# Second piece of the first edge sum: the parts of the next sort placed between later turns of the pair loop

## What was changed

Only the list of turns for the piece k = 1 changes; the number of parts, their order and their work stay. For k = 1 the parts of the sort stood after turns 3, 5, 8, 10, 12, 15, 17, 19, 22 and 24, and the parts of the table after 26, 29 and 31. They now stand after turns 10, 12, 13, 15, 17, 19, 20, 22, 24 and 26, and 27, 29 and 31. The first entry of every list is set back to 1. The other pieces have the same turns as before.

```diff
-        CUTS = [[1 + (INC[k] // U0 - 1) * 4 * w // (5 * EXTRAS) for w in range(EXTRAS + 1)] + [INC[k] // U0]
-                for k in range(len(sizes))]
+        LATER = [k == 1 for k in range(len(sizes))]
+        CUTS = [[1 + (INC[k] // U0 - 1) * (LATER[k] * EXTRAS + (4 - LATER[k]) * w) // (5 * EXTRAS)
+                 for w in range(EXTRAS + 1)] + [INC[k] // U0] for k in range(len(sizes))]
+        for cuts in CUTS:
+            cuts[0] = 1
```

## The computation

```python
loops = arange(N)
row = concatenate([src, loops]); col = concatenate([dst, loops])     # 400,000 edges + 12,500 loops
deg = segment_sum(ones_like(col), col, N)
norm = rsqrt(max(deg, 1))[row] * rsqrt(max(deg, 1))[col]             # 0 where deg is 0
xl = x @ W + b
x = layernorm(x + segment_sum(norm[:, None] * xl[col], row, N))      # layer one
x = layernorm(x + gat(x, src, dst, ...))                             # layer two
```

## The kernel as it stood

| | before |
|---|---|
| median of three runs | 8661.24 us |
| the profiled execution's own time | 8651.45 us |
| its span | 8649.7 us |
| GpSimd (POOL) busy | 6261.2 us (72%) |
| VectorE (DVE) busy | 5246.2 us (61%) |
| TensorE (PE) matmul busy | 4669.6 us (54%) |
| ScalarE (ACT) busy | 1116.1 us (13%) |
| first and last gather of layer one | 281.9 us and 4262.7 us |
| mean granted TensorE clock | 0.583 |

### Its profile

One profiled execution on the slowest core, in us unless ns is written; L12 is line 12 of the kernel. 1 busy time (PEld: TensorE's weight loads), 2 busy tenths in 40 slices (PEclk: granted clock), 3 DMA queues, 4 the chain that ended last, 5 costly groups with the idle time before them and its releaser, 6 DMA issues. The chain is left out here.

```text
span 8649.7 us, 116258 instructions
## 1 busy us (share of the span) xinstructions
PE 4669.6 (54%) x15968; PEld 3511.5 (41%) x15969; DVE 5246.2 (61%) x18949; ACT 1116.1 (13%) x3716; POOL 6261.2 (72%) x6561
## 2 busy tenths in 40 slices
PE   2174565664655654676644465465464564564555
PEld 1053454443444343454422344344343453443444
DVE  4877668567568567664554465455464564564568
ACT  1000000000000000000011231221221321311314
POOL 4576777777777777777567777777777777777774
PEclk9566766566666566665555555555555555555555
DMA  3121222222222222222142222222222222222222
GB/s 116 46 56 43 53 55 52 53 55 52 52 55 52 53 53 52 53 53 53 38 103 56 55 55 56 55 55 56 55 55 56 55 55 56 55 55 56 55 68 71
DMA packets 329424, 491.75 MB, mean 57 GB/s; under 512 B 113469, under 2 KB 225422, under 8 KB 328826
## 3 DMA queue, kind: packets, MB, share of 16 engines
q0 software_dynamic: 206400, 419.72, 20.8%
q1 hardware_dynamic: 83368, 49.02, 2.1%
q10 hardware_dynamic: 39314, 19.61, 0.8%
HBM read 456.73 MB, written 31.19 MB: 56 GB/s over the span
## 5 line engine op out<-in xcount | busy, mean ns | idle before, releaser
L632 POOL DMA_INDIRECT ring<-yt,gidx x3125 | 2990.9, 957 | 1046.6 <-issue 432.4
L1482 POOL DMA_INDIRECT ring<-hx,gidx x3125 | 2956.8, 946 | 955.1 <-issue 735.6
L1000 PE MATMUL ps_m<-ring,oh 128*128 x7808 | 2191.2, 424 | 1373.8 <-DVE oh L892 912.7
L1000 PEld LDWEIGHTS ps_m<-ring,oh 128*128 128x128 f32 x7808 | 1662.0, 272 | 1907.9 <-issue 1842.1
L1666 PE MATMUL ps_a<-ring,oh 128*128 x6444 | 1985.7, 486 | 367.3 <-DVE oh L1919 204.4
L1666 PEld LDWEIGHTS ps_a<-ring,oh 128*128 128x128 f32 x6444 | 1581.4, 306 | 771.6 <-issue 595.2
L892 DVE TENSOR_SCALAR oh<-iota_row,dloc 128x128 f32<-128x128 f32 x3904 | 1170.8, 300 | 614.5 <-issue 548.1
L899 DVE TENSOR_TENSOR y<-y,ps_m 128x128 f32 x3904 | 1120.8, 287 | 613.6 <-PE ps_m L1000 516.6
L1926 DVE SCALAR_TENSOR_TENSOR acc<-acc,fade,ps_a 128x130 f32 x3152 | 1102.2, 350 | 150.1 <-PE ps_a L1666 20.4
L1919 DVE TENSOR_SCALAR oh<-iota_row,dloc 128x128 f32<-128x128 f32 x3222 | 996.9, 309 | 273.3 <-PE ps_a L1666 219.2
L1541 ACT ACTIVATE ring<-ring,wcol 128x129 f32<-128x129 f32 x3125 | 918.4, 390 | 0.8
(11 more groups left out here) (284 smaller groups left out, 2129.0 us busy)
## 6 DMA issues: line engine op xcount, KB each, us to landing
ring<-yt,gidx POOLq DMA_INDIRECT x3125
ring<-hx,gidx POOLq DMA_INDIRECT x3125
xs<-in_x SPq DMA_DIRECT2D x48, 256.0 KB
hx<-hxs ACTq DMA_DIRECT2D x25, 260.0 KB
ring<-hx SPq DMA_DIRECT2D x25, 260.0 KB, 3.3
yt<-y SPq DMA_DIRECT2D x25, 256.0 KB, 2.6
x_dram<-x ACTq DMA_DIRECT2D x25, 256.0 KB
ring<-x_dram SPq DMA_DIRECT2D x25, 256.0 KB, 5.7
```

Of the source, the lines that this page charges most:

```text
L632: pool.indirect_dma_start(ring[:, c % RING0, :], None, yt, bass.IndirectOffsetOnAxis(gidx[:, k % 2, at:at + 1], 0)).then_inc(s_get[c % LAN ...
L1000: pe.matmul(ps_a[u % BUF0][:, :], oh[:, u % BUF0, :], ring[:, bass.ds(slot, 1), :].rearrange("p o f -> p (o f)"), start=True, stop=True).t ...
L1482: pool.indirect_dma_start(ring[:, (c + OFF) % RING, :], None, hx, bass.IndirectOffsetOnAxis(gidx[:, t % 2, r:r + 1], 0)).then_inc(s_gath[c ...
```

## On the chip

New time over old: 0.9959, so close to no change.

The changed kernel takes 8628.21 us (median of six runs, 8616.18 to 8631.5) against 8662.11 us for the kernel before (six runs, 8658.11 to 8665.19): 33.9 us less, a ratio of 0.9959 with a 95% interval of 0.9949 to 0.997. The two profiled executions differ by 8651.45 - 8616.18 = 35.3 us. The kernel before does not take the same time everywhere: 8662.11 us in these runs, 8652.76 us on the chip of the first four experiments and 8662.61 us on that of the last two.

What follows compares the result with a forecast made beforehand. Layer one was taken as bound by GpSimd's gathers, 1.25 us each; 38.8 us of queue stops go and 11 us return in the third piece, so 28 us stay: 8633 us, range 8620 to 8655 us.

Steps and rivals of the forecast that it cites:

- 38.8 us of lost queue time: Layer one, second piece: gather queue loses 11.3 + 17.2 us, 6.6 us and some 3.7 us waiting for pairs.
- 11 us come back as new stops in the third piece: Third piece: the queue stops 9 us at pair 98 and perhaps 2 us at the next part.
- the 102nd: Second piece: at 687 us the queue wants the first column needing 98 + 4 = 102 pairs, done near 716 us.
- The two parts were taken as 25 and 20 us: Second piece, kernel before: two sort parts of 25 and 20 us stand before the 102 pairs wanted.
- five margins of 5 us or more: Second piece, changed: parts end at 735, 777, 809, 854, 888 us; queue needs pairs at 760, 800, 820, 860, 900 us.
- 0.65 us for every pair: Second piece: a pair takes about 0.65 us (587 ns VectorE work), so pair 102 is done near 670 us.
- The new index list: After the change it comes near 1040 us and is wanted at 1082 us.
- the third piece started as before: VectorE has as much work in the second piece, so the third piece still starts near 1229 us.
- pair 98 of it: Third piece, changed: comes at about 1331 us, while the queue would want it at 1322 us.
- the queue wanted this pair at 1361 us there: Third piece, kernel before: the queue wanted pair 98 at 1361 us.
- all that follows shifts with the queue: From 1560 us on pairs run at the columns' pace, and all that follows shifts; 28 us stay.
- The other side, slower by renewed stops in the second and third pieces: Packed parts make pairs fall further behind, queue stops over 45 us, kernel ends at 8675 us; chance of slower 0.05.

Runs made afterwards that it cites:

- the first four experiments: Kernel before: three sort parts after turn 8, 1.0003; later turns in third piece alone, 0.9999; ring of 208, 0.9977. Changed kernel: first two parts put back, 0.999.
- the last two: Changed kernel with a ring of 176 columns in place of 192, 8646.55 us, 0.9981; with 208 columns, 8625.86 us, 0.9956.

## Looking back

### Why the prediction was right in its result, and where its steps missed

**What was foretold.** The forecast was 8633 us, 28 us less than before, with 8620 to 8655 us as the range: 38.8 us of lost queue time go, and 11 us come back as new stops in the third piece. Measured were 8628.2 us, 33.9 us less.

**The main cause.** In layer one GpSimd issues 3125 gathers in a row into a ring of 192 columns, and they set the pace of the layer. A place in the ring comes free when the pairs of its column are done, and a pair needs VectorE, which also does the parts of the next sort. In the kernel before, this queue stopped three times for matmuls, all in the second piece, for 28.5, 4.0 and 6.5 us beyond the usual gap, 39.0 us in all, since the ring of 192 columns was full while VectorE was sorting for the next piece in place of working off pairs. With the parts of the sort from turn 10 on, 1.2 us are left. The 37.8 us between are the source of the gain: the idle time ahead of the gathers fell from 1046.6 to 1008.8 us. Three runs show that it is this and not the move as such. The kernel before with a ring of 208 columns and no part moved had 19.4 us of stops and was 19.3 us faster. The same later turns in the third piece alone, where the queue never stopped, changed nothing (ratio 0.9999, 0.999 to 1.0009). In the changed kernel with its first two parts put back behind turns 3 and 5, the stops were 30.2 us and the kernel was only 7.6 us faster than the one before.

**That the 38.8 us of lost queue time in the second piece go: right.** 39.0 us by the timeline, of which 37.8 us went. The reason given for the largest stop (a pair behind two parts of the sort) is right, though the pair is not the 102nd: the first column of the piece waits for pair 98, which was done at 716.5 us, and the gather started at 717.2 us, before pair 102 was done at 718.6 us. The two parts were taken as 25 and 20 us. They kept VectorE for 19.5 and 19.7 us, each with 3.3 us of idle time behind it, so the sum is right. But moving just those parts would not have helped: in the kernel before with the first three parts all after turn 8, the 28.8 us stop became one of 33.6 us and the kernel was no faster (1.0003, 0.9993 to 1.0013). What the queue loses in total is set by the point at which the pairs are furthest behind it, here the first pair behind the fourth part, done at 808 us. Every stop ahead of that point is only an advance on it. The change helps as it puts five turns more ahead of the fourth part, so that in the changed kernel the first pair behind it (pair 241) is done at 869.6 us, and the queue asks for it at 868.8 us.

**That five margins of 5 us or more are left after the change: wrong at the fourth part, and by a little at the fifth.** The forecast took 0.65 us for every pair. That is the pace of the third piece (10.4 us per turn of 16 pairs, from 1328.57 to 1339.01 us). In the second piece a turn takes 12.5 us, or 0.78 us per pair: 8.5 us of work and some 4 us of idle time of VectorE ahead of it. So the first part began at 721 us, where the forecast's sum has about 710 us, and pair 102 was done at 679 us and not at 670 us (still ahead of the queue, which asked at 691 us). At the fourth part the sum had an end at 854 us and a queue that asks at 860 us. The pair behind it was done at 869.6 us and asked for at 868.8 us, seen as the one stop of 1.46 us. At the other four parts the margins were 20.8, 18.3, 5.3 and 3.8 us, where the sum had 25, 23, 11 and 12 us. That the miss cost no more has an element of luck: the queue came 9 us later than forecast too, by its own mean step (see the next point). The new index list came at 1041 us (1040 us foretold), 53 us ahead of the gather that needed it.

**That the third piece takes back 11 us: wrong, it took back nothing.** This is the term that makes the forecast too slow. Its one side was right: the third piece started as before, since VectorE had the same work, and pair 98 of it was done at 1330.3 us (1331 us foretold). In the windows of the changed kernel, the first 1330 us hold 1924 matmul records of `ring`, which is 240 + 624 + 98 pairs of two records, and 827 gathers:

```profile
0.00:1330.00 1330.00, 502.96 (x1924) 399.84 (x1924) 0.00 (x0) 0.00 (x0) 796.62 (x827) 0.69 0.23 62
```

The other side was mis-sized. The queue asks for that pair ahead of its 833rd gather, which in the timeline is the last of these rows (the first is the 828th):

```profile
1330.35 0.95 POOL L635 DMA_INDIRECT ring<-yt,gidx  x1 [0.30 <-PE ps_m L1003]
1331.60 0.94 POOL L635 DMA_INDIRECT ring<-yt,gidx  x1 [0.30 <-PE ps_m L1003]
1332.85 0.94 POOL L635 DMA_INDIRECT ring<-yt,gidx  x1 [0.30 <-DMA ring<-yt,gidx]
1334.10 0.94 POOL L635 DMA_INDIRECT ring<-yt,gidx  x1 [0.30 <-issue]
1335.34 0.95 POOL L635 DMA_INDIRECT ring<-yt,gidx  x1 [0.30 <-PE ps_m L1003]
1336.60 0.94 POOL L635 DMA_INDIRECT ring<-yt,gidx  x1 [0.30 <-issue]
```

It asked at 1336.3 us and not at 1322 us. The forecast counted 832 steps of 1.25 us, the median gather and its gap. The mean step was (1336.60 - 280.5 - 1.2) / 832 = 1.268 us, since some gathers take up to 1.37 us where the median is 0.944 us. 0.018 us on a step make 15 us over 832 of them, more than the stop that was forecast. Pair 98 was there 6.0 us ahead of the queue, and the least margin of the piece, at pair 161 behind the fourth part, was 4.8 us. So the 11 us stayed saved.

The trace of the kernel before already held the answer. The forecast said that the queue wanted this pair at 1361 us there. Its 833rd gather is this row, 14 us later:

```profile
1375.02 0.97 POOL L632 DMA_INDIRECT ring<-yt,gidx  x1 [0.30 <-issue]
```

Less the 39 us of stops, that gives 1336 us, which is when the queue asked after the change.

**That all that follows shifts with the queue: right.** From the last gather of layer one to the end there are 4387.0 us before and 4387.5 us after.

**The other side, slower by renewed stops in the second and third pieces: it did not come.** With the ring at 176 columns in the changed kernel, some 20 us less room (16 steps of the queue), the second piece had 22.1 us of stops again and the kernel was 16.1 us and not 33.9 us faster than the one before. Even then the third piece had none, since the delay of the second covered it: the queue asked for its pair 98 at 1336.8 us there, as late as with 192 columns.

### What to carry to other kernels

Where one queue paces a stage and another engine frees its buffers, compare the two along the whole stage: the stops add up to the greatest lag of the freeing side behind the undisturbed queue. To take away the cause of one stop need not gain the length of that stop, and moving a foreign task helps only as far as it lowers that greatest lag. Before a filler is moved, ask whether the queue stops there at all; a cheap test of such a theory is some more room in the ring, which here gave back 16 columns x 1.26 us, and at most the stops.

For a race between two engines over hundreds of steps take the mean step measured over the stretch (idle time between turns and slow outliers in it), not the median of one instruction, and take it from the stretch in question: 16 pairs took 12.5 us in one piece and 10.4 us in the next. Where the trace of the kernel before has the event itself, read it there.

### What the runs showed of the hardware that was not expected

In the second piece VectorE is idle for some 4 us ahead of each turn of 16 pairs. In its timeline in the changed kernel, the first instruction of one turn, the last of the same, and the first of the next:

```profile
699.80 0.33 DVE L895 TENSOR_SCALAR oh<-iota_row,dloc 128x128 f32<-128x128 f32 x1 [3.96 <-issue]
...
707.96 0.29 DVE L902 TENSOR_TENSOR y<-y,ps_m 128x128 f32 x1
712.20 0.45 DVE L895 TENSOR_SCALAR oh<-iota_row,dloc 128x128 f32<-128x128 f32 x1 [3.96 <-issue]
```

The 16 pairs take 8.5 us and the gap 4 us, and VectorE waits in it for nothing that the profile shows. From 596 to 1230 us, about the second piece, these waits come to 149.3 us in 39 waits before, and 148.2 us in 42 after, so the change did not touch them.

The gap is not the same in all pieces, though the code of a turn is. It is mostly some 4 us in the second, fourth and sixth piece (medians of 3.94 to 3.97 us in the two kernels) and 1.1 to 1.4 us in the others. The starts of two turns in a row in the third piece, 10.4 us apart:

```profile
1328.57 0.29 DVE L895 TENSOR_SCALAR oh<-iota_row,dloc 128x128 f32<-128x128 f32 x1 [1.52 <-issue]
...
1339.01 0.34 DVE L895 TENSOR_SCALAR oh<-iota_row,dloc 128x128 f32<-128x128 f32 x1 [1.52 <-PE ps_m L1003]
```

The difference, some 2.5 us a turn, bears on the case: 11 turns start ahead of the pair behind the fourth part in the kernel before, so by estimate 11 x 2.5 = 28 us of its lag of 39 us come from it.

What makes the gap was not tried. The kernel has VectorE load 16 block numbers into registers at the start of every turn, which the profile does not count as busy, and that may be a part of it. Why the second, fourth and sixth piece have more stays open. The Trainium skill has a rule that would make such a gap, in "Runtime: NRT & Kernel Launch", section "Instruction fetch mechanics": the instruction memory is filled ahead in sequence, and a taken branch to a page that is not held must fetch it first. The trace speaks against it here, as far as its records go. A gap of nearly that size also stands where no jump back is made, ahead of the first turn of the piece and of the first turn behind a part:

```profile
598.18 0.68 DVE L895 TENSOR_SCALAR oh<-iota_row,dloc 128x128 f32<-128x128 f32 x3 [3.42 <-issue]
...
743.63 0.29 DVE L895 TENSOR_SCALAR oh<-iota_row,dloc 128x128 f32<-128x128 f32 x1 [3.28 <-issue]
```

And from 620 to 688 us, with six gaps of 3.96 to 3.98 us, all DMA packets in the trace are of the gathers, and none is of its two queues for instructions:

```profile
DMA packets 1728, 3.54 MB, mean 52 GB/s; under 512 B 864, under 2 KB 864, under 8 KB 1728
## 3 DMA queue, kind: packets, MB, share of 16 engines
q0 software_dynamic: 1728, 3.54, 20.6%
```

The Trainium skill says in "Perfetto Trace Analysis", section "Optimization Strategy", that the same gap repeating for a stretch on the engine that should be full can mean too little room for the next tile. The stops here were three single ones in one piece of seven and no repeating gap. More room cured them all the same: in the kernel before, 16 ring columns more took 39.0 us of stops to 19.4 us.
